# A state-space layer with experts: a group's tokens go to two halves of the matmul array, and the state's token scale becomes a row read from DRAM

## The edit

- First product: the tokens' columns stream against the 64 columns of `bT` as weights, one half of the tokens to each half of the array's columns, so that the result has states on partitions (64 for each half of the tokens) and needs no transpose.
- The scale per token, `rinv`, then lies along the free dimension. It is transposed on TensorE in the first stage, written to DRAM, and read back for each group, repeated on 64 partitions for each half.
- The scan is done in two parts of 256 tokens on 64 partitions each, and the state is copied from the first to the second between them.
- The output product and the last 48 FFN rows take their tokens' halves from different 64 rows of the array, alternating (tiles 0, 2, 1, 3). Weights for them (`cT`, the last rows of `w2`) and the decay are loaded twice.

```diff
+    GH = G // 2
...
-        bu = take(GT * N_STATE).rearrange("p (t n) -> p t n", n=N_STATE)
-        hs = take(G)[0:N_STATE, :]
+        bu = take(GH)
+        hs = take(G)[:, 0:GH]
...
+        def state_rows(half):
+            return slice(half * N_STATE, (half + 1) * N_STATE)
+        def rest_rows(half):
+            return slice(UP_AT, UP_AT + REST) if half == 0 else slice(0, REST)
+        def half_cols(half):
+            return slice(half * GH, (half + 1) * GH)
...
+            def load_rinv(g):
+                for half in range(2):
+                    sp.dma_start(rinv_b[state_rows(half), g % 2, :],
+                                 rinv_rows[g * GT + 2 * half:g * GT + 2 * half + 2, :].rearrange("t p -> (t p)")
+                                 .partition_broadcast(N_STATE)).then_inc(rinv_loaded[g % 2], 16)
+            sp.wait_ge(rinv_stored[0], 16)
+            for g in range(2):
+                load_rinv(g)
...
+            def a0_keep_rinv(half):
+                act.wait_ge(a0_logits_ready, 8 * (half + 1))
+                nc.scalar.activation(rinvT[:, half, :], ps[0:HT, 7, 2 * P:3 * P], ACT.Copy).then_inc(rinvT_ready, 1)
+                act.wait_ge(rinvT_ready, half + 1)
+                act.dma_start(rinv_rows[half * HT:(half + 1) * HT, :], rinvT[:, half, :]
+                              ).then_inc(rinv_stored[half], 16)
...
             def bu_scale(n):
+                dve.wait_ge(rinv_loaded[n % 2], 32 * (n // 2 + 1))
                 dve.wait_ge(bu_ready, n + 1)
-                tt(bu, ps[:, 0, 0:GT * N_STATE].rearrange("p (t n) -> p t n", n=N_STATE),
-                   rinv[:, n * GT:(n + 1) * GT].unsqueeze(2).to_broadcast([P, GT, N_STATE]), ALU.mult
-                   ).then_inc(bu_scaled, 1)
+                tt(bu, ps[:, 0, 0:GH], rinv_b[:, n % 2, :], ALU.mult).then_inc(bu_scaled, 1)
             def scan(n):
-                dve.wait_ge(buT_ready, n + 1)
-                nc.vector.tensor_tensor_scan(hs, lam_b[:, :], ps[0:N_STATE, 1, :], 0.0, ALU.mult, ALU.add
-                                             ).then_inc(hs_ready, 1)
+                dve.wait_ge(bu_scaled, n + 1)
+                do(nc.vector.tensor_tensor_scan(hs[state_rows(0), :], lam_b[state_rows(0), :], bu[state_rows(0), :], 0.0,
+                                                ALU.mult, ALU.add))
+                nc.vector.tensor_copy(carried[state_rows(1), :], hs[state_rows(0), GH - 1:GH]).then_inc(carry_ready, 1)
+                dve.wait_ge(carry_ready, n + 1)
+                nc.vector.tensor_tensor_scan(hs[state_rows(1), :], lam_b[state_rows(1), :], bu[state_rows(1), :],
+                                             carried[state_rows(1), :], ALU.mult, ALU.add).then_inc(hs_ready, 1)
...
-                tt(h[c % HR][at_p, :], gate[s % 2][at_p, :], ps[at_p, up, :], ALU.mult).then_inc(h_made, 1)
+                if s < CH - 1:
+                    last = tt(h[c % HR], gate[s % 2], ps[:, up, :], ALU.mult)
+                else:
+                    for half in range(2):
+                        last = tt(h[c % HR][rest_rows(half), half_cols(half)], gate[s % 2][at_p, half_cols(half)],
+                                  ps[at_p, up, half_cols(half)], ALU.mult)
+                last.then_inc(h_made, 1)
...
             def bu_product(n):
                 pe.wait_ge(xT_ready, n + 1)
-                for t in range(GT):
-                    for c in range(DC):
-                        last = mm(ps[:, 0, t * N_STATE:(t + 1) * N_STATE], xT[:, c, t * P:(t + 1) * P],
-                                  bT[:, c, :], start=c == 0, stop=c == DC - 1)
+                for c in range(DC):
+                    for half in range(2):
+                        last = mm(ps[state_rows(half), 0, 0:GH], bT[:, c, :], xT[:, c, half_cols(half)],
+                                  start=c == 0, stop=c == DC - 1)
                 last.then_inc(bu_ready, 1)
-            def bu_transpose(n):
-                pe.wait_ge(bu_scaled, n + 1)
-                for t in range(GT):
-                    last = tp(ps[0:N_STATE, 1, t * P:(t + 1) * P], bu[:, t, :], ident[:, :])
-                last.then_inc(buT_ready, 1)
             def y_product(n):
                 pe.wait_ge(hs_ready, n + 1)
-                for t in range(GT):
-                    last = mm(ps[:, t // 2, (t % 2) * D:(t % 2 + 1) * D], hs[:, t * P:(t + 1) * P], cT[:, :],
+                for t in (0, 2, 1, 3):
+                    at_n = state_rows(t // 2)
+                    last = mm(ps[:, t // 2, (t % 2) * D:(t % 2 + 1) * D], hs[at_n, t % 2 * P:(t % 2 + 1) * P], cT[at_n, :],
                               start=True, stop=True)
...
-                at_p = hidden_rows(s)
-                w = shd[:, s, :] if s < 2 else w2[at_p, s - 2, :]
-                for t in range(GT):
+                for t in (0, 2, 1, 3):
+                    at_p = slice(0, P) if s < CH - 1 else rest_rows(t // 2)
+                    w = shd[:, s, :] if s < 2 else w2[at_p, s - 2, :]
```

More of the change, by code:

```diff
@@ L83, in build @@
     parts = nc.dram_tensor("parts", [T, D], F32).ap()
+    rinv_rows = nc.dram_tensor("rinv_rows", [NT, P], F32).ap()
     kept_xT = nc.dram_tensor("kept_xT", [P, DC * G], F32).ap()
@@ L130, in build @@
         bT = sb("bT", [P, DC, N_STATE])
-        cT = sb("cT", [N_STATE, D])
+        cT = sb("cT", [2 * N_STATE, D])
         gT = sb("gT", [P, DC, E])
@@ L136, in build @@
         bias_row = sb("bias_row", [P, E])
-        loglam = sb("loglam", [N_STATE, 1])
-        lam = sb("lam", [N_STATE, 1])
-        lam_b = sb("lam_b", [N_STATE, G])
+        loglam = sb("loglam", [2 * N_STATE, 1])
+        lam = sb("lam", [2 * N_STATE, 1])
+        lam_b = sb("lam_b", [2 * N_STATE, GH])
+        rinv_b = sb("rinv_b", [2 * N_STATE, 2, GH])
+        carried = sb("carried", [2 * N_STATE, 1])
         ident = sb("ident", [P, P])
@@ L223, in build @@
         a0_lT = [take(G)[0:E, :] for _ in range(2)]
+        rinvT = take(2 * P)[0:HT, :].rearrange("p (h n) -> p h n", n=P)
         at[0] = 0
@@ L276, in build @@
         bu_scaled = sem("bu_scaled")
-        buT_ready = sem("buT_ready")
+        rinv_ready = sem("rinv_ready")
+        rinvT_ready = sem("rinvT_ready")
+        rinv_stored = sems("rinv_stored", HALVES)
+        rinv_loaded = sems("rinv_loaded", 2)
+        carry_ready = sem("carry_ready")
         hs_ready = sem("hs_ready")
@@ L318, in build @@
         block = ctx.enter_context(nc.Block())
-        CONSTS = 16
+        CONSTS = 19
         WEXP_LOADS = 1 + 1 + PIECES
@@ L390, in _ @@
                              (ssmw_row, ssm_w.partition_broadcast(P)),
-                             (loglam[:, :], log_lambda.rearrange("(n a) -> n a", a=1)),
+                             (loglam[state_rows(0), :], log_lambda.rearrange("(n a) -> n a", a=1)),
+                             (loglam[state_rows(1), :], log_lambda.rearrange("(n a) -> n a", a=1)),
                              (bias_row[:, :], gate_bias.partition_broadcast(P)),
-                             (cT[:, :], CT), (ffnw_col[:, :], ffn_w_col),
+                             (cT[state_rows(0), :], CT), (cT[state_rows(1), :], CT), (ffnw_col[:, :], ffn_w_col),
                              (shgu[:, :, :, :], shguT), (w13[:, 0, :, :], w13T[:, 0, :, 0:FULL]),
@@ L398, in _ @@
                              (w2[:, 0:FT - 1, :], w2T[0:FULL, :].rearrange("(f p) d -> p f d", p=P)),
-                             (w2[UP_AT:UP_AT + REST, FT - 1, :], w2T[FULL:, :]),
+                             (w2[rest_rows(0), FT - 1, :], w2T[FULL:, :]), (w2[rest_rows(1), FT - 1, :], w2T[FULL:, :]),
                              (shd[:, :, :], shdT)):
@@ L432, in _ @@
                 store_part(g)
+                if g + 2 == FIRST:
+                    sp.wait_ge(rinv_stored[1], 16)
+                sp.wait_ge(bu_scaled, g + 1)
+                load_rinv(g + 2)
                 if g == 1:
@@ L508, in _ @@
                 load_x(g, g)
+            for g in range(FIRST + 1, FIRST + 3):
+                load_rinv(g)
             sp.wait_ge(part_kept, 16)
@@ L517, in _ @@
                         load_x(g + 5, g + 5)
+                    if t == 2 and g + 3 < GROUPS:
+                        sp.wait_ge(bu_scaled, g + 2)
+                        load_rinv(g + 3)
             for t in range(GT):
@@ L604, in a0_copy_products, with a0_rms @@
                 nc.scalar.activation(a0_lT[g % 2], ps[0:E, 4 + g % 2, :], ACT.Copy).then_inc(a0_lT_ready, 1)
+            def a0_rms(half):
+                of_half = slice(half * HT, (half + 1) * HT)
+                act.wait_ge(ms_x_ready, half + 1)
+                nc.scalar.activation(rinv[:, of_half], rinv[:, of_half], ACT.Sqrt, bias=rms_eps[:, :]
+                                     ).then_inc(rms_x_ready, 1)
+            def a0_keep_rinv(half):
[4 more added lines that the diff above has]
+                              ).then_inc(rinv_stored[half], 16)
             def a0_keep_logits(g):
+                if g % 8 == 7:
```

(31 more changed lines are left out.)

## What the kernel has to compute

```python
xn = layernorm(x)
# part 1: a state-space layer and a dense FFN
u  = xn / rms(xn) * ssm_w
Bu = u @ B_w.T                      # 64 states per token
h_t = sigmoid(log_lambda) * h_{t-1} + Bu_t
y  = hs @ C_w.T + D_skip * u
x1 = xn + y
z  = x1 / rms(x1) * ffn_w
a  = x1 + (silu(z @ w1.T) * (z @ w3.T)) @ w2.T      # 688 hidden rows
# part 2: 32 experts, 8 chosen per token, and a shared expert (256 hidden rows)
r  = sum over the 8 chosen e of w_e * expert_e(xn)
s  = (silu(xn @ sh_gate.T) * (xn @ sh_up.T)) @ sh_down.T
out = x + a + r + s
```

## Where the time went without the edit

| what | before |
|---|---|
| median of three runs | 1818.65 us |
| span of the profiled execution | 1817.6 us |
| TensorE busy | 1728.4 us (95%) |
| VectorE busy | 1009.1 us (56%) |
| GpSimd busy | 1031.5 us (57%) |
| chain that ended last | TensorE 74%, GpSimd 14% (all of it the scatter of rows), idle at issue 5%, VectorE 4% |
| TensorE busy from 530 to 1440 us (experts) | 908.2 of 910 us |
| TensorE busy from 1440 to 1817 us (late groups) | 360.9 of 377 us |
| GpSimd's last gather issued | at 1774.2 us |

### Profiler output for the unedited kernel

The page is one execution under the profiler, slowest core; times in us unless marked ns, Lnnn a source line. Parts: engine busy times, 40 slices in busy tenths (PEclk is TensorE's granted clock), DMA queues, the critical chain, the costliest instruction groups (busy, mean ns, idle before and its releaser), DMA issues.

```text
span 1817.6 us, 27587 instructions
## 1 busy us (share of the span) xinstructions
PE 1728.4 (95%) x8358; PEld 1277.1 (70%) x8360; DVE 1009.1 (56%) x2896; ACT 652.5 (36%) x1349; POOL 1031.5 (57%) x1042
## 2 busy tenths in 40 slices
PE   7796899799979999999999999999999999999996
PEld 3463565466658888888998888888999766666663
DVE  7588555733324444445554666666777445555555
ACT  6520222122234444444444444444444322222220
POOL 0001777777777777773001766666653277777770
PEclk9797899899989999999999999999999999999998
DMA  5971333236689999997556998999988634433331
GB/s 165 329 239 46 134 139 129 106 128 253 228 283 291 298 292 299 294 295 236 175 176 198 298 288 272 285 281 278 280 267 260 206 116 123 123 111 110 109 110 34
DMA packets 264216, 376.42 MB, mean 207 GB/s; under 512 B 29972, under 2 KB 228744, under 8 KB 263816
## 3 DMA queue, kind: packets, MB, share of 16 engines
q1 hardware_dynamic: 214776, 231.96, 40.9%
q0 software_dynamic: 49152, 142.67, 23.6%
q10 hardware_dynamic: 144, 0.03, 0.0%
HBM read 190.52 MB, written 184.03 MB: 206 GB/s over the span
## 4 chain that ended last, share of the span: by engine, by line
PE 74%; POOL 14%; issue 5%; DVE 4%; DMA 1%; ACT 1%; SPq 0%; DVEq 0%; POOLq 0%
PE ps L1351 29%; POOL sorted_rows L552 14%; PE ps L1365 14%; PE ps L1264 11%; PE ps L1339 7%; PE ps L1281 6%; PE ps L1184 2%; PE ps L1177 1%; PE ps L1217 1%; PE ps L1246 1%; PE ps L1233 1%; PE ps L1256 1%; DMA big<-in_x 1%; DMA parts<-arena 1%; DVE big L1014 1%
## 5 line engine op out<-in xcount | busy, mean ns | idle before, releaser
L563 POOL DMA_INDIRECT xe<-results,slots x384 | 388.0, 1010 | 379.9 <-DMA results<-arena 198.6
L1351 PE MATMUL ps<-arena 128*128 128x256 f32 (+1 forms) x3072 | 577.2, 336 | 11.4 <-DVE arena L1105 10.7
L1351 PEld LDWEIGHTS ps<-arena 128*128 128x128 f32 x3072 | 456.4, 191 | 105.0 <-ACT arena L681 64.4
L552 POOL DMA_INDIRECT sorted_rows<-big,slots x256 | 260.5, 1018 | 246.1 <-DVEq L873 168.3
L1105 DVE COPY arena<-big 128x512 f32 x384 | 160.0, 438 | 351.1 <-PE ps L1351 326.4
L1365 PE MATMUL ps<-big,arena 128*128 x1152 | 296.6, 380 | 0.3 <-DVE arena L1113 0.3
L552 POOL DMA_INDIRECT sorted_rows<-xe,slots x256 | 249.0, 973 | 78.0 <-issue 78.0
L1264 PE MATMUL ps<-arena,w 128*128 128x512 f32 x640 | 289.4, 595 | 0.0
L654 ACT ACTIVATE arena<-ps 128x512 f32<-128x512 f32 (+1 forms) x128 | 76.3, 596 | 565.4 <-PE ps L1264 521.4
L994 DVE TENSOR_TENSOR arena<-arena,ps 128x512 f32<-128x512 f32 (+1 forms) x128 | 88.0, 688 | 314.8 <-ACT arena L654 313.3
L686 ACT ACTIVATE arena<-ps 128x256 f32<-128x256 f32 x288 | 110.3, 383 | 381.9 <-PE ps L1351 381.9
(11 more groups left out here) (185 smaller groups left out, 1390.3 us busy)
## 6 DMA issues: line engine op xcount, KB each, us to landing
arena<-sorted_rows SPq DMA_DIRECT2D x288, 288.0 KB, 3.8
results<-arena SPq DMA_DIRECT2D x288, 256.0 KB, 3.7
sorted_rows<-big SPq DMA_DIRECT2D x2, 9216.0 KB, 48.4
big<-in_x SPq DMA_DIRECT2D x32, 512.0 KB, 4.7
xe<-results,slots POOLq DMA_INDIRECT x384, 3.9
out<-xe SPq DMA_DIRECT2D x48, 128.0 KB, 3.8
big<-in_wexp SPq DMA_DIRECT2D x1, 5632.0 KB, 20.4
parts<-arena SPq DMA_DIRECT2D x9, 512.0 KB, 3.3
```

The lines of the kernel that those rows point to most:

```text
L552: pool.indirect_dma_start(out=sorted_rows[half], out_offset=bass.IndirectOffsetOnAxis(ap=slots[:, half * HT + t, k:k + 1], axis=0), in_=ro ...
L563: pool.indirect_dma_start(out=gathered_at[place(i)][:, k, :], out_offset=None, in_=results[half], in_offset=bass.IndirectOffsetOnAxis(ap=s ...
L1351: last = mm(ps[:, 2 + n % 2, (2 * u + s) * P:(2 * u + end) * P], wgu[n % 2][:, s, at_w:at_w + INNER], rT[n % 2][:, (2 * c + s) * P:(2 * c ...
```

## A guess before measuring

TensorE was taken to bound the late groups and GpSimd's scatters the early half. Late groups' 10 us and about 2 us from prologue and group 0 made 12 to 14 us off: 1805 us, 8 in 10 between 1791 and 1817.

## Measured

Faster: a run takes 0.97% less time than it did.

The changed kernel takes 1801.84 us, the median of four runs (1801.21 to 1806.44), against 1819.66 us for the kernel before, run beside it. The ratio is 0.9903, with a 95% interval of 0.989 to 0.9916: some 18 us, 1%, faster. The profiled execution's span fell from 1817.6 to 1800.4 us, by 17.2 us.

A forecast was written before the change was run, and what follows sets the result against it.

The forecast's parts named there:

- The late groups are bound by TensorE: Eight late groups: TensorE sets the time, with a chain of waits, all matmuls, repeating every 46.48 us.
- Four matmuls in two halves need five slots of time instead of eight: First product, output product, last 48 FFN rows: five slots for eight, saving 0.5 us on the first, about 0.65 on each other.
- the 2.2 forecast: Late group: total saving in us from the first product, its transposes, the output product and the last 48 FFN rows.
- The 3.9 us that the forecast gave for halves wholly side by side: Late group: saving on the four pieces if the halves overlapped wholly; one after the other it would be 0.4 us.
- The scan, now in two parts, gives back about 0.8 us in each late group: Before the output product: scans cost about 0.3 us more, TensorE arrives 0.43 us earlier, so about 0.8 us of stall.
- Net 1.3 to 1.4 us in seven groups, 0.6 in the last, 10 us in all: Late half: saving per group after the scan stall, 1.3 to 1.4 us in seven, 0.6 in the last, 10 us total.
- In the early half only the prologue and group 0 count, 2 us: Early half: GpSimd's scatters set the end once they start, so only prologue and group 0 save, about 2 us.
- The case against: Late groups: halves do not overlap, 0.4 us saved meets 0.8 us scan stall; scale's DRAM trip holds first group 2 us: 1823 us.

## Afterwards

### Why the prediction was right, and where its steps were off

The forecast was 1805 us, between 1791 and 1817, and faster; measured were 1801.84 us. That the total came so close is in part luck: the late groups gave 15.2 us where 10 were forecast, and the 2.1 us that came from ahead of them came in another way than the 2 us forecast there. The main cause is shown: in the seven late groups that still prepare a next one, TensorE sets the pace, and matmuls that use half the array run side by side when they lie in different halves. With this done for the last 48 FFN rows alone, that piece fell from 1.92 to 1.07 us, and a late group from 46.48 to 45.62 us, all else as before. In the whole change a late group gains 2.33 us from the three pieces in halves and 0.44 from the transposes that are gone, and gives back 0.66 to a longer wait for the scan and 0.04 elsewhere; the first product and the transposes were not run alone.

- *The late groups are bound by TensorE, so what it saves there comes out of the time.* Right. A late group fell by 2.07 us, the stretch from the first late group to the last by 15.2 of the 17.2 us in all.
- *Four matmuls in two halves need five slots of time instead of eight, because the second record of each must follow the first.* This is the term that was mis-sized: they need four, and about 0.2 us besides. The eight records of the output product start in pairs (at 1547.24, 1547.56, 1547.78 and 1547.99 us in one late group, and the next piece at 1548.30), and the piece fell from 1.92 to 1.07 us, where about 1.27 was forecast. The Trainium skill, TensorEngine Tiling (Array Packing), Key Properties, has tiles loading and multiplying in parallel; the trace agrees, with 1.07 us for 1.92. The same section of the Trainium skill says that a change of mode drains the array. In these traces eight records over the full array take 1.73 us by their starts, and the same eight in one half took 1.92. Four slots of 0.216 us make 0.86, and the piece took 1.07; three products in a row took 2.79, which is twelve slots (2.59 us) and 0.2. So about 0.2 us is paid once for each stay in the halves, by estimate; that it is a drain is not shown. With 0.62, 0.44, 0.85 and 0.86 us the four pieces gave 2.77 us a late group instead of the 2.2 forecast. The 3.9 us that the forecast gave for halves wholly side by side do not follow from the rows: half of the three pieces with the transposes whole is 3.2 us by successive starts, and 3.7 at most by the row totals.
- *The scan, now in two parts, gives back about 0.8 us in each late group.* Right in kind, and 0.66 us in size. The scan grew by 0.44 us (1.20 to 1.64) instead of 0.3, but in the kernel before it had ended 0.28 us ahead of the output product. With the scan moved ahead of the 2.8 us sum that VectorE does before it, the wait was gone, and a late group fell from 44.41 to 43.75 us, the kernel to 1798.5 us. In the first late group no sum stands before the scan, TensorE did not wait, and the gain was 2.80 us (47.10 to 44.30).
- *Net 1.3 to 1.4 us in seven groups, 0.6 in the last, 10 us in all.* It was 2.07 us in six groups, 2.80 in the first, and nothing in the last: there VectorE's sums of five tiles follow the last product of hidden rows and set the end, 56.7 us from the group's start before and 56.8 after.
- *In the early half only the prologue and group 0 count, 2 us.* That the rest does not count is right: TensorE now waits 18.8 us for the scatters before the experts, and with 9 us of matmuls put back into the early groups the kernel took 1802.39 us. The 2 us did not come that way, though. Group 0 began 2.55 us earlier (88.96 to 86.41), yet the first scatter was issued at 171.52 us, against 171.55. By the trace, part of the lead went in group 0: TensorE waited 2.07 us for the scan, which stands behind VectorE's routing work, and did the eight records that follow the output product in 3.40 us instead of 1.99, at a granted clock of 0.50 (from 117 to 119 us). Another part went behind group 0, where TensorE waited 4.76 us for VectorE and the first step of group 1 took 10.14 us instead of 9.03. Both kernels began that step at the lower clock (0.50 of full speed, 1.2 GHz), but from 148 to 150 us it was still 0.50 in the changed kernel, and 0.74 in the kernel before. With TensorE kept busy in that wait by matmuls of zeros the clock was 1.00 and the step took 7.03. In five other kernels with this early half the first scatter was issued anywhere from 170.74 to 172.17 us, so how much of the lead reaches it is not settled by one profile.
- *The late groups began 2.1 us earlier all the same (1434.95 to 1432.81).* The scatter's last row landed at 511.9 instead of 513.5 us, in 2.44 us after its issue instead of 4.72. In the kernel before, 2 MB of weights and a 512 KB block were requested at 501 us, close to it, and the DMA engines were busy nearly all the time from 504 to 512 us (share 0.96 and more); in the changed kernel the request came at 484 us, and the share was 0.28. In all six other kernels the request came by 494 us, and the last row landed 2.42 to 2.44 us after its issue. That makes the early request a candidate for these 1.7 us, but no run moves it alone, and what it is worth at the end is not shown: in the profiles of five other kernels with this early half the late groups began anywhere from 1431.4 to 1436.9 us, a wider range than the effect.
- *The case against: no overlap, and the scale's trip through DRAM holding the first group.* Neither came. VectorE's first scaling, at 70.71 us, was released by TensorE's product and not by the load of the scale.

### What to carry to other kernels

Matmuls with 64 rows or 64 columns that follow each other are worth putting into both halves of the array where TensorE sets the pace, and by these runs it is the halves that count, not a strict alternation of four. When a piece on TensorE gets shorter, look at what it hid: here a scan behind a sum had been just in time, and moving it ahead of the sum gave another 3.3 us (4.2 us by the late groups' stretch). And count a saving only where its engine sets the end: the early groups saved as much TensorE time as the late ones, and nearly all of it became idle time ahead of a scatter (18.8 us for 1.6).

### What the runs showed that was not expected

- Four float32 matmuls, two in one half and then two in the other, overlap as fully as four that alternate: 1.07 us in both orders, 1802.06 against 1801.84 us for the kernel.
- A wait on TensorE cost more than its own length, since the granted clock was 0.50 behind it. The 16 records of a step took 9.03 us after a wait of 3.56 us in the kernel before, and 9.51 to 10.21 us after waits of 3.91 to 4.76 us in five kernels with the change; with the wait filled by matmuls of zeros they took 7.03. The length of the wait alone does not set it: the shortest of the five, 3.91 us, stood before the slowest step, 10.21.
- A scan of 64x256 took 0.68 us starting from zero, and 0.75 with the starting state read from a tile; the scan of 64x512 before took 1.20. Split in two with a copy of one column (0.15 us) it takes 1.64 us.
